# Accumulating transfers in place of GpSimd additions, and an earlier softmax, in the last stage of a four-layer kernel

**Profile.** The page is one execution under the profiler, slowest core; times in us unless marked ns, Lnnn a source line. Parts: engine busy times, 40 slices in busy tenths (PEclk is TensorE's granted clock), DMA queues, the critical chain, the costliest instruction groups (busy, mean ns, idle before and its releaser), DMA issues.

```text
span 1999.8 us, 34445 instructions
## 1 busy us (share of the span) xinstructions
PE 1609.9 (81%) x9231; PEld 1156.8 (58%) x9294; DVE 1585.7 (79%) x3630; ACT 1183.0 (59%) x2419; POOL 648.7 (32%) x640
## 2 busy tenths in 40 slices
PE   0176988888778388899888888998889988888884
PEld 0032222227667276777667766777677766776674
DVE  6898788858988468878887888778887888788876
ACT  0197677754644366666566656665666556665663
POOL 2001566641410124233322343233423342234222
PEclk9998577759889689999999999999999988999998
DMA  6600566554323110010101010011001110101000
GB/s 197 191 0 11 154 181 176 170 181 198 145 105 141 53 32 27 28 42 26 37 26 42 26 37 26 28 41 37 26 26 42 33 30 26 42 26 37 26 11 32
DMA packets 89707, 135.75 MB, mean 68 GB/s; under 512 B 7713, under 2 KB 73761, under 8 KB 86322
## 3 DMA queue, kind: packets, MB, share of 16 engines
q1 hardware_dynamic: 89650, 135.10, 21.2%
HBM read 84.75 MB, written 50.33 MB: 68 GB/s over the span
## 4 chain that ended last, share of the span: by engine, by line
DVE 35%; PE 23%; issue 13%; POOL 3%; ACT 2%; DVEq 1%; DMA 1%; POOLq 0%; ACTq 0%; SPq 0%
PE bank L1148 9%; DVE X L887 6%; DVE X L1333 4%; PE bank L1214 3%; POOL whi L969 3%; PE bank L1194 3%; DVE X L1286 2%; DVE x L1290 2%; PE bank L1163 2%; DVE X L1273 2%; DVE wlo L1325 2%; DVE X L1328 2%; PE bank L1173 2%; PE bank L1177 1%; PE bank L1174 1%
## 5 line engine op out<-in xcount | busy, mean ns | idle before, releaser
L1148 PE MATMUL bank<-X 128*128 128x240 f16 (+1 forms) x5184 | 654.0, 281 | 69.9 <-ACT X L1009 46.7
L1148 PEld LDWEIGHTS bank<-X 128*128 128x128 f16 x5184 | 519.7, 102 | 172.9 <-ACT X L1009 43.7
L1019 ACT ACTIVATE X<-bank,X 128x256 f32<-128x256 f32 x256 | 117.7, 472 | 198.1 <-DVE X L1273 198.0
L464 PE MATMUL bank<-hbf,whi 128*128 128x450 bf16 (+2 forms) x577 | 175.9, 445 | 52.3 <-DVE hbf L641 23.0
L1194 PE MATMUL bank<-X 128*128 128x256 f32 x512 | 165.1, 480 | 32.3 <-ACT X L1069 32.0
L981 POOL TENSOR_TENSOR X<-X 128x512 f16<-128x512 f32 x96 | 138.7, 1470 | 115.6 <-ACT X L1009 115.6
L887 DVE SCALAR_TENSOR_TENSOR X<-X 128x225 f32<-128x225 f32 (+1 forms) x320 | 154.3, 555 | 9.6 <-DVE X L887 8.6
L1194 PEld LDWEIGHTS bank<-X 128*128 128x128 f32 x512 | 117.5, 241 | 60.8 <-ACT X L1069 40.4
L1286 DVE SCALAR_TENSOR_TENSOR X<-X 128x512 f32<-128x512 f32 x64 | 71.7, 1121 | 99.5 <-ACT X L1062 99.5
L976 POOL TENSOR_TENSOR wbuf<-wlo,x 128x1024 f32<-128x1024 f32 x32 | 87.8, 2743 | 172.9 <-ACT wlo L1091 172.9
L464 PEld LDWEIGHTS bank<-hbf,whi 128*128 128x128 bf16 x640 | 65.4, 118 | 130.8 <-issue 79.1
(11 more groups left out here) (218 smaller groups left out, 3468.0 us busy)
## 6 DMA issues: line engine op xcount, KB each, us to landing
X<-in_x SPq DMA_DIRECT2D x32, 512.0 KB, 6.9
xin<-in_x SPq DMA_DIRECT2D x64, 256.0 KB, 2.7
x_scratch<-x SPq DMA_DIRECT2D x64, 256.0 KB, 2.0
xin<-x_scratch SPq DMA_DIRECT2D x32, 512.0 KB, 3.9
out<-wbuf SPq DMA_DIRECT2D x32, 512.0 KB, 2.8
X<-in_band SPq DMA_DIRECT2D x8, 1536.0 KB, 10.1
xm_scratch<-xms SPq DMA_DIRECT2D x64, 128.0 KB, 2.5
X<-xm_scratch SPq DMA_DIRECT2D x8, 1024.0 KB, 7.0
```

The lines of the kernel that those rows point to most:

```text
L464: ins = nc.tensor.matmul(o[:, :, yo, xo], w[:, n, tap, :], r[:, :, yi, xi], start=opens, stop=closes and tap == which[-1], skip_group_chec ...
L1019: nc.scalar.activation(ex[:, b, h, :], bank[:, (7, 4)[b], h * PIX:(h + 1) * PIX], ACT.Exp, bias=nmax[:, n:n + 1], accum_out=esum[:, n:n + ...
L1148: ins = nc.tensor.matmul(o[:, :, xo], w[:, 3 * g + tap, m, :], v[:, r, pair, :, e, xi], start=(part == 0 and tap == 1 and e == 0), stop=(p ...
```

**Timings so far.**

| what | before |
|---|---|
| median of three runs | 1994.51 us (1988.43 to 2013.83) |
| the profiled execution | 2001.65 us |
| its span | 1999.8 us |
| TensorE busy | 1609.9 us (81%) |
| VectorE busy | 1585.7 us (79%) |
| ScalarE busy | 1183.0 us (59%) |
| GpSimd busy | 648.7 us (32%) |
| chain that ended last | VectorE 35%, TensorE 23%, issue 13%, GpSimd 3% |
| mean granted TensorE clock | 0.889 of full speed |

**Task.**

```python
# layer 1: only the first 64 channels are convolved
x = x + concat([depthwise_13x13(mix(gn(x)[:, :64])), gn(x)[:, 64:]])   # y is the convolved half
# layer 2: attention over the 256 pixels of each image, then a gate
f = theta(gn(x))^T @ phi(gn(x));  p = softmax(f)
x = x + sigmoid(Wo @ (p @ g(gn(x))) + bo) * gn(x)
# layer 3: quantized 3x3 convolution in three weight slices
v = round(clip(gn(x)) * 127) / 127 * 0.6;  fv = v + 0.1 * v**3
q = 4 * adc(conv3x3(fv, g[0])) + 2 * adc(conv3x3(fv, g[1])) + adc(conv3x3(fv, g[2])) + adc(conv3x3(fv, g[2]))
x = x + q * output_factor + bias
```

**Modification.**

`y_scratch` goes away. GpSimd issues transfers that add `y` to `x1_scratch` in device memory during stage two, eight of 1 MB, and the last stage waits for all of them ahead of its first load. `x3` is stored to the output by SyncE once it is ready, and GpSimd issues a second transfer for each batch that adds the scaled output sums plus bias to it there. ScalarE now makes sums, scale and bias in one operation (into `fo`) and no longer copies `x3` with bias. `dac` becomes a 16-bit integer. In VectorE's even step the maxima, the statistics of the next batch and the reciprocals stand ahead of `ends` and the recombination into `yy`; in the odd step `dif` is made later. ScalarE's order changes too: the high parts of `vf` are split over two steps, and one of the three roundings, one bank copy and the normalization move.

```diff
+            def add_to_x1(q):
+
+                pool.wait_ge(s["s_y"], YSTEPS * (q + 1))
+                pool.dma_start(x1_bc[:, q * CCH:(q + 1) * CCH, :], yt[:, q % 2], accum_op=ALU.add).then_inc(y_st[q % 2], 16)
...
-            def residual(b, r, n):
-
-                pool.wait_ge(fx_ld[r], n * 16)
-                pool.wait_ge(fy_ld, b * 16 + 16)
-                pool.tensor_tensor(quad(fx, r)[0:PD], quad(fx, r)[0:PD], fyq, ALU.add).then_inc(s["s_x2"], 1)
...
                 if live(c, NQ):
                     pool.wait_ge(s["s_qs"], c + 1)
-                    pool.wait_ge(s["s_xb"], c + 1)
-                    wait(pool, o_st[rc], 16 * (i + (j - 8) // 4))
-                    pool.tensor_tensor(fo[:, rc].rearrange("p b q -> p (b q)"), q1, xb[:, rc], ALU.add).then_inc(s["s_o"], 1)
+                    pool.wait_ge(o_st[rc], 16 * (i + (j - 8) // 4) + 16)
+                    pool.dma_start(out_cb[:, bass.ds(c * BS_, BS_), :], fo[:, rc], accum_op=ALU.add).then_inc(acc_st[rc], 16)
...
                 if odd:
-                    normal()
+                    evacuate(5, 1)
+                    rounded(7, 2)
+                else:
+                    high(4, 1)
+                    high(4, 2)
...
                     turned(1)
-                    b = batch(i, j, 7)
+                    normal()
+                    gates()
+                    b, r = batch(i, j, 7), ring(j, 7)
                     if live(b, NQ):
                         act.wait_ge(s["s_sum"], b + 1)
-                        nc.scalar.activation(q1, q1, ACT.Copy, scale=ofs[:, 0:1]).then_inc(s["s_qs"], 1)
-                    gates()
-                    high(0)
-                    high(1)
-                    high(2)
-                    b, r = batch(i, j, 3), ring(j, 3)
-                    if live(b, NQ):
-                        wait(act, s["s_o"], b - 1)
+                        wait(act, acc_st[r], 16 * (i + (j - 7) // 4))
                         settled(act)
-                        nc.scalar.activation(xb[:, r], quad(x3, r).rearrange("p b q -> p (b q)"), ACT.Identity,
-                                             bias=vecs[:, 4:5]).then_inc(s["s_xb"], 1)
+                        nc.scalar.activation(fo[:, r].rearrange("p b q -> p (b q)"), q1, ACT.Identity, bias=vecs[:, 4:5],
+                                             scale=ofs[:, 0:1]).then_inc(s["s_qs"], 1)
+                    high(3, 0)
                 else:
                     evacuate(4, 0)
                     turned(0)
                     turned(1)
-                    rounded(0)
                     normal()
                     gates()
-                    rounded(1)
-                    evacuate(4, 1)
-                    rounded(2)
+                    rounded(6, 0)
+                    rounded(6, 1)
...
                 def even_step():
                     halves(6, 2)
+                    top(0)
+                    top(1)
+                    b, r = batch(i, j, 0), ring(j, 0)
+                    if live(b, NQ):
+                        dve.wait_ge(fx_ld[r], 16 * (i + j // 4) + 16)
+                        for n in range(2):
+                            V.bn_stats(bq[:, 0, n, :], quad(fx, r)[:, n, :]).then_inc(s["s_gn2"], 1)
+                    inverse(0)
+                    if live(b, NQ):
+                        for n in range(2, BS_):
+                            V.bn_stats(bq[:, 0, n, :], quad(fx, r)[:, n, :]).then_inc(s["s_gn2"], 1)
+                    inverse(1)
+                    if live(b, NQ):
+                        squares(0, s["s_gn2"], b)
                     ends(6, 2)
...
-                    top(0)
-                    top(1)
+                    if live(b, NQ):
+                        dve.wait_ge(s["s_grp2"], b + 1)
+                        variance(0, s["s_gn2"], b, bank[:, 4, 0:6 * BS_])
...
-                    inverse(0)
-                    inverse(1)
-                    b, r = batch(i, j, 0), ring(j, 0)
-                    if live(b, NQ):
-                        dve.wait_ge(s["s_x2"], b + 1)
-                        for n in range(BS_):
-                            V.bn_stats(bq[:, 0, n, :], quad(fx, r)[:, n, :]).then_inc(s["s_gn2"], 1)
-                        squares(0, s["s_gn2"], b)
-                        dve.wait_ge(s["s_grp2"], b + 1)
-                        variance(0, s["s_gn2"], b, bank[:, 4, 0:6 * BS_])
```

More of the change, by code:

```diff
@@ L111, in build @@
         xm_dram = nc.dram_tensor("xm_scratch", (NB, PD, PIX), F32, kind="Internal").ap()
-        y_dram = nc.dram_tensor("y_scratch", (NB, PD, PIX), F32, kind="Internal").ap()
         x_cb = d["x"].rearrange("b c p -> c b p")
@@ L115, in build @@
         xm_ob = xm_dram.rearrange("b o p -> o b p")
-        y_cb = y_dram.rearrange("b c p -> c b p")
+        x1_bc = x1_dram.rearrange("c b p -> b c p")
         X = sb("X", [P, NB, PIX])
@@ L221, in build @@
         nmax, esum, rsum = (carve(2 * TS_) for _ in range(3))
-        dac, k2, q1 = (w.rearrange("p a b c -> p (a b c)")[:, 0:2 * BCOLS].bitcast(F32) for w in (whi, wmid, wlo))
-        xb = x1flat[:, 4 * COLS:8 * COLS].rearrange("p (r q) -> p r q", r=2)
+        k2, q1 = (w.rearrange("p a b c -> p (a b c)")[:, 0:2 * BCOLS].bitcast(F32) for w in (wmid, wlo))
+        dac = whi.rearrange("p a b c -> p (a b c)")[:, 0:BCOLS].bitcast(I16)
         ifs, ofs = (sb(n, [P, 1]) for n in ("ifs", "ofs"))
@@ L239, in build @@
             "s_gsub", "s_gact", "s_gscale", "s_gexp", "s_xt", "s_xtc", "s_diag", "s_toe", "s_y", "s_ybank",
-            "s_x2", "s_gn2", "s_grp2", "s_pow2", "s_g2", "s_proj", "s_thph", "s_v", "s_f", "s_mx", "s_ex", "s_rc", "s_pn",
+            "s_gn2", "s_grp2", "s_pow2", "s_g2", "s_proj", "s_thph", "s_v", "s_f", "s_mx", "s_ex", "s_rc", "s_pn",
             "s_tr", "s_pt", "s_wy", "s_tg", "s_u", "s_x3", "s_gn3", "s_grp3", "s_pow3", "s_rb3", "s_dac", "s_ki", "s_k2",
             "s_fv", "s_dif", "s_vf", "s_vhi", "s_vlo", "s_cc", "s_cb", "s_ca", "s_mc", "s_sd", "s_t", "s_yy", "s_yi", "s_clamp",
-            "s_q", "s_sum", "s_qs", "s_xb", "s_o", "s_fac",
+            "s_q", "s_sum", "s_qs", "s_fac",
         ]}
@@ L260, in build @@
         fx_ld = [sem(f"s_fx{k}") for k in range(2)]
-        fy_ld = sem("s_fyld")
         o_st = [sem(f"s_ost{k}") for k in range(2)]
+        acc_st = [sem(f"s_acc{k}") for k in range(2)]
         block = ctx.enter_context(nc.Block())
@@ L738, in step @@
                     sp.dma_start(gneg, d["gneg"]).then_inc(s["s_gld"], 16)
[L739 to L744, removed]
+            pipeline(sp, NCH, 2, 2, 0, step)
         @block.tensor
@@ L830, in _ @@
             pool.tensor_tensor(gpos, gpos, gneg, ALU.subtract).then_inc(s["s_gsub"], 1)
+            for k in range(8):
+                pool.wait_ge(x1_st[k], 16 * NT // 8)
+            add_to_x1(0)
             pool.wait_ge(s["s_gmax"], 1)
             pool.partition_all_reduce(wred[:, 11:12], wred[:, 10:11], P, RMAX).then_inc(s["s_gmaxall"], 1)
-            for k in range(8):
-                pool.wait_ge(x1_st[k], 16 * NT // 8)
+            add_to_x1(1)
             pool.wait_ge(s["s_gact"], 1)
@@ L845, in _ @@
             pool.tensor_tensor(u6[:, :, 1, :], gmid, u6[:, :, 1, :], ALU.subtract).then_inc(s["s_gsub"], 1)
+            add_to_x1(2)
             for n in range(NG3):
+                if n == 1:
+                    add_to_x1(3)
                 pool.wait_ge(s["s_gact"], 7 + n)
@@ L849, in _ @@
                     .then_inc(s["s_gready"], 1)
+            for q in range(4, NCH):
+                add_to_x1(q)
         @block.vector
@@ L895, in _ @@
             pipeline(dve, PD // 2, CCH, CCH, 0, step)
-        fx, fy, x3 = xin, g1, x1
+        fx, x3 = xin, x1
         fo = wbuf[:].rearrange("p a b -> p (a b)")[:, 0:2 * BCOLS].rearrange("p (r b q) -> p r b q", r=2, b=BS_)
-        fyq = fy[:].rearrange("p a b q -> p (a b) q")
         def batch(i, j, lag):
@@ L922, in _ @@
             sp.wait_ge(s["s_mix"], NT)
+            for k in range(2):
+                sp.wait_ge(y_st[k], 16 * NCH // 2)
             def step(t, j, i):
@@ L926, in step @@
                     return
+                b, r = batch(i, j, 4), ring(j, 4)
+                if live(b, NQ):
+                    sp.wait_ge(s["s_x3"], b * 2 + 2)
+                    sp.dma_start(out_cb[:, bass.ds(b * BS_, BS_), :], quad(x3, r)).then_inc(o_st[r], 16)
                 b, r = batch(i, j, 0), ring(j, 0)
                 if live(b, NQ):
-                    wait(sp, s["s_x3"], b * 2 - 2)
                     sp.dma_start(quad(fx, r), x1_dram[:, bass.ds(b * BS_, BS_), :]).then_inc(fx_ld[r], 16)
[L931 to L936, removed]
-                if live(b, NQ):
-                    sp.wait_ge(s["s_o"], b + 1)
-                    sp.dma_start(out_cb[:, bass.ds(b * BS_, BS_), :], fo[:, r]).then_inc(o_st[r], 16)
-            pipeline(sp, NT, 4, 8, 7, step)
+            pipeline(sp, NT, 4, 8, 4, step)
             for k in range(2):
                 sp.wait_ge(o_st[k], 16 * NQ // 2)
```

(42 more changed lines are left out.)

**After the run.** The kernel now needs 9.8% less time.

| | before | after |
|---|---|---|
| median | 2000.2 us (1988.43 to 2013.83) | 1804.57 us (1790.4 to 1816.37) |
| ratio, 95% interval | 1 | 0.9017 [0.8926, 0.9107] |
| span of the profiled execution | 1999.8 us | 1788.8 us |
| TensorE busy | 1609.9 us (81%) | 1509.6 us (84%) |
| VectorE busy | 1585.7 us (79%) | 1480.3 us (83%) |

What follows compares the result with a forecast made beforehand. The prediction took TensorE's gaps to bound the last stage: 4.7 us a batch, capped at 3.8, counted as 2.6, makes 83 us over 32 batches, less some 7 us at the stage boundary. It forecast 1918 us, range 1870 to 1975.

Steps and rivals of the forecast that it cites:

- TensorE's gaps cap it at 3.8: Last stage: TensorE is nearly full, and its two largest gaps, 3.8 us a batch, are about all the change can win.
- The new order: VectorE's even step, last stage: maxima ahead of ends and recombination take some 2.7 us a batch off the chain.
- GpSimd's addition beside VectorE's two additions: Last stage: removing GpSimd's addition shortens two VectorE additions from 3.46 us to about 0.7 each, giving up to 2 us.
- the prediction's own terms: VectorE's part, last stage: 2.7 us from maxima first and up to 2 from faster additions, 4.7 us a batch.
- New small waits will take some back: Last stage: waits for splits of vf and transposes reduce the 3.8 us a batch; no separate size given.
- The discount from 3.8 to 2.6: Last stage: allowing for new small waits, 2.6 us a batch is counted where TensorE's gaps allow 3.8.
- The boundary of the stages: Before the last stage's first load: the last 1 MB accumulating transfer must land, costing some 7 us.
- The way to be slower: GpSimd's transfer issue, some 4 us longer than the addition, delays vf's low parts: 1.4 us net, about 2040 us; slower 0.11.

**Why the prediction was wrong: the direction was right, the size was not.**

**The main cause.** A batch of the last stage is one serial chain, first through VectorE, then through TensorE, and the change shortened VectorE's part in two ways: the softmax of the even step no longer stands behind other additions, and VectorE's operations no longer wait beside GpSimd's. With the new order of the even step alone the kernel took 1903.44 us, 98 us less than 2001.17; with the transfers and the rest of the change, but the old order of that step, 1909.94 us, 91 us less; with both 1804.57 us, 197 us less.

**The step that failed: "TensorE's gaps cap it at 3.8".** The prediction had summed 4.7 us a batch that leave VectorE's part, then capped them at the two largest gaps of TensorE, as if its 36 us of work a batch were fixed, and took 2.6 us. The cap was too low by its own view: a third gap, 1.1 us a batch before the score matmuls, was left out, and with it the 4.7 us would have fitted. And the work was not fixed, as part of it ran at a lowered clock. The matmuls of a batch kept TensorE busy 36.24 us at a mean granted clock of 0.92; in batches of the same kernel where the clock held at 1.00 it was 33.06 us, with gaps of 6.5 us, and in the kernel after 32.24. A batch now takes 33.91 us in all, less than TensorE's busy time before. Matmuls put into the gaps of the kernel before, 4.1 us of busy time a batch, did not make it slower (1985.6 us, ratio 0.995 [0.990, 0.9999]). Over the stage the gain was 6.29 us a batch (39.93 to 33.64), where 2.6 was forecast.

**The new order, forecast at 2.7 us a batch:** right. Alone it gave 2.84 us (39.93 to 37.09), and 2.6 to 2.8 between batches at full clock.

**GpSimd's addition beside VectorE's two additions, forecast at up to 2 us:** right. They went from 3.46 to 1.29 us, and when an addition of that size was put back on GpSimd they went to 2.99 us and the kernel from a median of 1804.57 to 1867.28 us (one run), 1.80 us a batch.

**Left out of the sum.** The gate's second operation on VectorE went from 1.54 to 0.70 us in the odd step, as two thirds of GpSimd's low parts no longer run back to back beside it, since ScalarE makes the high parts in two steps. That this split did it is read from the timelines; it was not tried alone. (With the new order of the even step alone the operation kept its mean of 1.11 us; with an addition put back on GpSimd ahead of it, it stayed at 0.69.) VectorE's limiting of `dac`, on the chain too, took 0.43 us now that `dac` holds 16-bit integers, and 0.69 before. Without the cap the prediction's own terms, 4.7 us, give about 150 us and a time near 1850 us; with 0.84 and 0.26 for these two and some 0.95 for the clock, below, they come to 6.75 us a batch, where the middle of the stage gained 6.55 (40.44 to 33.89).

**"New small waits will take some back":** they did, but little. TensorE waits 1.37 us a batch for VectorE's additions called `ends`, which now stand behind the softmax, and its clock held at 1.00 all the same. The discount from 3.8 to 2.6 had no row behind it.

**The boundary of the stages, forecast at 7 us lost:** too high for the boundary itself. The last accumulating transfer and the first load take 13.01 us on the chain, against 10.65 for store, load and addition. Two other kernels with the new first stages began the last stage's first timed operation at 717.4 and 718.2 us, three with the old ones at 709.1 to 713.3, some 4 to 9 us earlier; what lies ahead of the boundary in that was not looked into, and each is a single execution.

**The way to be slower, that issuing the transfer would hold GpSimd 4 us longer than the addition:** it did not happen. The issue took 1.33 us, the addition 2.80.

**What the clock gave.** In the middle of the stage batches of the kernel before took 39.4 to 39.6 or 41.1 to 41.2 us, by whether a fallen clock lay on the chain. That makes 1.66 us in 16 of 28 batches, some 0.95 us of the mean. With the new order alone the clock fell in 18 of 28 batches, with the rest of the change alone in all 28; with both it held at 1.00 in every one. That shorter gaps are the reason is not shown: three batches of the kernel before held 1.00 with their gaps open, and with the gaps filled 10 of 28 still fell.

**What to carry to other kernels.**

An engine's busy time is a cap only if its clock, and what runs beside it, stay as they are: read the granted clock of each stretch before using busy time as a floor, and recompute the work from a stretch in which the clock was full. Sum all gaps, not the largest. When a batch is one serial chain through two engines, the savings on it add up (here 98 and 91 us to 197), and an off-path engine is on the path wherever its operation lengthens one of the chain's; here it paid to move its work to transfers, though they landed late.

**What the runs showed of the hardware.**

- A two-input VectorE addition in SBUF was held beside a GpSimd addition: twice the second of a pair, 0.69 us long by itself, took over 2 us and ended 0.55 to 0.56 us after GpSimd's addition. The Trainium skill, "SBUF — State Buffer", section "SBUF: two separate sides", says that whichever of the two starts first holds the shared port pair for the whole instruction; the trace agrees (0.56 us in the kernel before, 0.55 with the addition put back).
- The granted clock averaged 0.66 of full speed over 5.00 us, part of the stretch at the lower of its two levels (1.2 and 2.4 GHz), behind stretches with 1.64 of 4.90 and 7.53 of 9.10 us busy; in some batches it fell also behind gaps that were filled to 4.13 of 5.00 us (0.67), while it held behind others filled to 5.17 of 6.00 us, and in three batches of the kernel before it held with the gaps unfilled. The Trainium skill, "TensorE: Matmul & The Clock Gate", Part 1, says that activity releases the throttle; the runs agree in direction (from 700 to 1700 us a mean of 0.98 with the gaps filled, 0.93 without), but what decided between these batches stays open.
- An accumulating transfer is cheap to issue and slow to land: 512 KB took 1.33 us of GpSimd and a median of 5.8 us to land, where the plain store of the same size landed in 3.2; 1 MB took a median of 15.0 us from issue to landing, where the plain store of `y` took 4.7. The last stage waited for the last of these (9.41 us on the chain); between its batches, 34 us apart, no wait for one shows.
